# Three interleaved streams with two PSUM banks each, and state transposes by DMA in place of TensorE

**Trace summary.** How to read it: one execution, slowest core, us unless ns; L and a number is a source line. 1 busy time by engine, 2 the same in 40 slices (tenths; PEclk the granted TensorE clock), 3 DMA queues, 4 the chain that set the end, 5 groups by cost and what they waited for, 6 DMA issues and landing times.

```text
span 1164.7 us, 24662 instructions
## 1 busy us (share of the span) xinstructions
PE 1105.2 (95%) x8530; PEld 668.9 (57%) x8530; DVE 993.9 (85%) x2105; ACT 926.7 (80%) x1705; POOL 679.2 (58%) x616
## 2 busy tenths in 40 slices
PE   6799999999999999999999999999999999999885
PEld 4345666655566655556665655566555556666553
DVE  5578988898998889899888989888898988889852
ACT  2568888888888888888888888888888888888852
POOL 1125556666555666655666665566666556666654
PEclk9899999999999999999999999999999999999986
DMA  4000110101111010111101011110101111010000
GB/s 102 18 19 19 38 37 19 36 18 36 36 36 36 18 37 18 36 36 36 36 18 36 18 36 36 36 36 18 36 18 36 36 36 36 18 41 6 19 19 19
DMA packets 72174, 35.59 MB, mean 31 GB/s; under 512 B 4176, under 2 KB 71888, under 8 KB 72144
## 3 DMA queue, kind: packets, MB, share of 16 engines
q1 hardware_dynamic: 72144, 35.21, 10.7%
HBM read 26.81 MB, written 8.39 MB: 30 GB/s over the span
## 4 chain that ended last, share of the span: by engine, by line
PE 42%; issue 19%; POOL 16%; DVE 13%; ACT 8%; POOLq 0%; DVEq 0%; DMA 0%; SPq 0%; ACTq 0%
PE b_rz L839 16%; POOL state_parts L405 6%; POOL active L427 5%; PE b_p L977 4%; PE b_h L839 4%; PE b_x L839 4%; PE b_x L856 3%; POOL ln_rstd L388 2%; DVE x L713 2%; DVE ln_stats L626 2%; PE b_q L935 2%; ACT node_parts L490 2%; PE b_h L849 2%; POOL x_b L414 1%; DVE agg_parts L665 1%
## 5 line engine op out<-in xcount | busy, mean ns | idle before, releaser
L839 PE MATMUL b_rz<-agg_parts,w_agg 128*128 128x512 f16 x960 | 267.3, 381 | 6.4 <-DVE agg_parts L665 2.7
L405 POOL TENSOR_TENSOR state_parts<-state,state_parts 128x512 f16<-128x512 f32 x160 | 189.7, 1186 | 142.7 <-ACT state_parts L513 141.9
L839 PE MATMUL b_rz<-state_parts,w_state 128*128 128x512 f16 x768 | 230.7, 382 | 0.7
L427 POOL TENSOR_TENSOR active<-normed,sigm 128x512 f32<-128x512 f32 x128 | 163.1, 1274 | 87.4 <-ACT sigm L536 87.4
L497 ACT ACTIVATE rgate<-b_rz,gate_bias 128x512 f32<-128x512 f32 x160 | 109.5, 684 | 59.6 <-PE b_rz L839 59.6
L839 PEld LDWEIGHTS b_rz<-agg_parts,w_agg 128*128 128x128 f16 x960 | 89.8, 100 | 115.0 <-DVE agg_parts L665 45.2
L431 POOL TENSOR_TENSOR active_parts<-active,active_parts 128x512 f16<-128x512 f32 x128 | 153.8, 1202 | 1.4 <-ACT active_parts L540 1.4
L502 ACT ACTIVATE b_rz<-b_rz,gate_bias 128x512 f32<-128x512 f32 x160 | 105.8, 661 | 45.4 <-PE b_rz L839 45.4
L665 DVE TENSOR_TENSOR agg_parts<-b_x,agg_parts 128x512 f16<-128x512 f32 x160 | 110.3, 689 | 28.1 <-ACT agg_parts L494 23.7
L494 ACT ACTIVATE agg_parts<-b_x 128x512 f16<-128x512 f32 x160 | 95.6, 597 | 47.1 <-PE b_x L856 46.9
L839 PE MATMUL b_x<-agg_parts,w_agg 128*128 128x512 f16 x480 | 130.4, 381 | 0.0
(11 more groups left out here) (132 smaller groups left out, 2104.2 us busy)
## 6 DMA issues: line engine op xcount, KB each, us to landing
xin<-in_x_dram SPq DMA_DIRECT2D x32, 256.0 KB, 2.8
adj_in<-in_adj_dram SPq DMA_DIRECT2D x32, 256.0 KB, 2.9
xres<-in_x_dram SPq DMA_DIRECT2D x32, 256.0 KB, 3.2
out_dram<-xout SPq DMA_DIRECT2D x32, 256.0 KB, 2.4
w_in<-in_L_gnn_W_dram SPq DMA_DIRECT2D x2, 256.0 KB, 4.3
gru_in<-in_L_gnn_weight_dram SPq DMA_DIRECT2D x1, 320.0 KB, 3.4
rms_w_rows<-in_L_gnn_rms_weight_dram SPq DMA_DIRECT2D x1, 256.0 KB, 3.4
w_ih_in<-in_L_gnn_w_ih_dram SPq DMA_DIRECT2D x1, 192.0 KB, 2.8
```

The source lines that it names most:

```text
L405: pool.tensor_tensor(state_parts[s][:, LO, :], state[s][:, :], state_parts[s][:, HI, :], ALU.subtract).then_inc(h_lo[s], 1)
L427: pool.tensor_tensor(active[c][:, :], normed[c][:, :], sigm[c][:, :], ALU.mult)\
L839: ins = pe.matmul(out[:, :], w[:, wp, g * P:(g + 1) * P], parts[:, ap, :], start=(first and k == 0), stop=(last and k == len(which) - 1))
```

**Timings so far.**

| | before |
|---|---|
| median time | 1167.13 us |
| the profiled execution: its own time, its span | 1166.47 us, 1164.7 us |
| TensorE matmul (PE) busy | 1105.2 us, 95% |
| VectorE (DVE) busy | 993.9 us, 85% |
| ScalarE (ACT) busy | 926.7 us, 80% |
| GpSimd (POOL) busy | 679.2 us, 58% |
| mean busy share of the DMA queue that carries the loads and stores | 10.7% |
| granted TensorE clock, mean | 0.981 |

**Reference program.**

```python
h = relu(layernorm(x))
A = (adj != 0)
for l in range(5):                       # gated graph network
    m = h @ weight[l]
    agg = einsum('bij,bid->bjd', A, m)   # sum over neighbours
    h = gru_cell(agg, h, w_ih, w_hh, b_ih, b_hh)
x = x + h * nodemask
h = relu(layernorm(x))
agg = epsilon * h + adj @ h              # second network
h = silu(rmsnorm(agg @ W1 + b1, rms_weight))
out = x + h @ W2 + b2
```

**Change tried.** There are three streams instead of two, a third of the layers' span apart (STEP 39 and SPAN 195, so 65 offsets). Each has two PSUM banks: b_g takes r, then the state's part of n, then z, one after another, and b_a takes the aggregate and then the input's part of n. So hidden_n now waits for r to be read, and gate_z waits until hidden_n has been read. The transposes on TensorE and the copies by ScalarE out of PSUM are gone; SP issues one DMA from SBUF to SBUF per half, that transposes four 128x128 blocks of fp16, and one DMA with eight blocks for the first state of each iteration. The layers of an iteration wait for these DMAs where they waited for the copies. SP's program is unrolled; the other engines keep a loop. The stages start and end with the streams one by one as before. All offsets are new.

```diff
-STREAMS = 2
-STEP = 26
+STREAMS = 3
+STEP = 39
...
-        b_rz = [bank(f"b_rz{s}") for s in range(STREAMS)]
-        b_h = [bank(f"b_h{s}") for s in range(STREAMS)]
-        b_x = [bank(f"b_x{s}") for s in range(STREAMS)]
+        b_g = [bank(f"b_g{s}") for s in range(STREAMS)]
+        b_a = [bank(f"b_a{s}") for s in range(STREAMS)]
...
 # the order of the streams, phase j of round i
+            def phase(i, j):
+                nxt = (j + 1) % STREAMS, i + (j + 1) // STREAMS
+                late = (j - 1) % STREAMS, i - 1 if j > 0 else i - 2
+                for t in range(GAP):
+                    for age in range(STREAMS):
+                        s, n, at_t = (j - age) % STREAMS, i if age <= j else i - 1, t + GAP * age
+                        if exists(s, n):
+                            layer(s, n, at_t // STEP, at_t % STEP)
+                    if exists(*late):
+                        tail(*late, t + GAP, None)
+                    if exists(j, i - 1):
+                        tail(j, i - 1, t, i if exists(j, i) else None)
+                    if exists(*nxt):
+                        prepare(*nxt, t)
...
 # SP
+            def flip(s, part, done):
+                return sp.dma_start_transpose(node_parts[s][:, part, :].rearrange("p (g d) -> p g d", g=GRAPHS),
+                                              state_parts[s][:, part, :]).then_inc(done, 16)
+
+            def flip_first(m):
+                sp.wait_ge(node0_ready, m + 1)
+                sp.dma_start_transpose(state0_parts[:, :, :].rearrange("p a (g d) -> p (a g) d", g=GRAPHS),
+                                       node0_parts[:, :, :].rearrange("p a c -> p (a c)"))\
+                    .then_inc(state0_parts_ready, 16)
...
+                if at_layer(q, "flip_hi") and l < LAYERS - 1:
+                    sp.wait_ge(h_hi[s], LAYERS * n + l + 1)
+                    flip(s, HI, node_hi[s])
+                if at_layer(q, "flip_lo") and l < LAYERS - 1:
+                    sp.wait_ge(h_lo[s], LAYERS * n + l + 1)
+                    flip(s, LO, node_lo[s])
...
 # ScalarE
-            def copy_state0(m):
-                act.wait_ge(state0_turned, m + 1)
-                act.activation(state0_parts[:, :, :], half_view(b_q), ACT.Copy).then_inc(state0_parts_ready, 1)
-
-                if at_layer(q, "copy_hi") and l > 0:
-                    act.wait_ge(turned_hi[s], (LAYERS - 1) * n + l)
-                    act.activation(node_parts[s][:, HI, :], half_view(b_x[s])[:, HI, :], ACT.Copy)\
-                        .then_inc(node_hi[s], 1)
...
 # TensorE
-                if at_layer(q, "turn_hi") and l > 0:
-                    pe.wait_ge(h_hi[s], k - 1)
-                    turn(b_x[s], state_parts[s], HI).then_inc(turned_hi[s], 1)
...
-                if at_layer(q, "turn_lo") and l > 0:
-                    pe.wait_ge(h_lo[s], k - 1)
-                    turn(b_h[s], state_parts[s], LO).then_inc(turned_lo[s], 1)
...
-                        pe.wait_ge(node_hi[s], (LAYERS - 1) * n + l)
-                    aggregate(b_x[s], nodes, HI, edges[s])
+                        pe.wait_ge(node_hi[s], 16 * ((LAYERS - 1) * n + l))
+                    aggregate(b_a[s], nodes, HI, edges[s])
...
+                if at_layer(q, "hidden_n"):
+                    pe.wait_ge(r_ready[s], k)
+                    gate(b_g[s], w_state, NEW, old, ALL, True, True).then_inc(hn_done[s], 1)
                 if at_layer(q, "gate_z"):
-                    pe.wait_ge(r_ready[s], k)
-                    gate(b_rz[s], w_state, UPD, old, ALL, True, False)
-                    gate(b_rz[s], w_agg[l], UPD, agg_parts[s], ALL, False, True).then_inc(z_done[s], 1)
+                    pe.wait_ge(rhn_ready[s], k)
+                    gate(b_g[s], w_state, UPD, old, ALL, True, False)
+                    gate(b_g[s], w_agg[l], UPD, agg_parts[s], ALL, False, True).then_inc(z_done[s], 1)
```

More of the change, by code:

```diff
@@ L40 @@
 GRAPHS = 4
-STREAMS = 2
-STEP = 26
+STREAMS = 3
+STEP = 39
 AT_LAYER = dict(
[L46 to L53, removed]
+    hidden_r_hi=6, hidden_r_lo=8, agg_of_hi=7, agg_of_lo=8, input_r=15, input_n=19, hidden_n=20, gate_z=27,
+    agg_hi=12, sigmoid_r=20, sigmoid_z=30, tanh=29, state_hi=37,
+    agg_lo=8, reset=17, add_input=19, z_state=25, mix=26, new_state=27, edges=33,
+    state_lo=33,
+    flip_hi=22, flip_lo=27,
 )
 AT_TAIL = dict(
[L57 to L70, removed]
+    back=3, sums=24, gram=29, mean_sq=32, rows=39, chunk0=35, chunk1=44, chunk2=49, chunk3=54,
+    project0=66, project1=74, project2=77, project3=82, turn_adj=63,
+    spread1=12, spread0=23, relu1=21, sums_hi=28, copy_rows=38, sigmoid0=44, sigmoid1=47, sigmoid2=56, sigmoid3=60,
+    hi0=52, hi1=60, hi2=71, hi3=73, node_hi0=35,
+    x1=0, stats1=1, seen1=1, moments1=4, sums_lo=24, gram_prod=24,
+    mean_sq_read=26, norm0=35, norm1=38, norm2=50, norm3=52, out=83, stats0=9, seen0=12, moments0=13,
+    norm0_in=24, node_lo0=36, add_epsilon=58,
+    silu0=36, silu1=36, silu2=49, silu3=65, x1_b2=21, pow1=11, pow_ms=26, pow0=17, lo0=46,
+    lo1=51, lo2=70, lo3=70, state0=62,
+    load_adj=13, load_res=55, load_x=49, store=93, flip_first=57,
 )
@@ L80, in gnn_pair_kernel @@
     COLS = GRAPHS * N
-    ROUNDS = B // (GRAPHS * STREAMS)
+    COUNT = B // GRAPHS
+    FULL = COUNT // STREAMS
     SPAN = LAYERS * STEP
-    HALF = SPAN // 2
+    GAP = SPAN // STREAMS
     SUM_SCALE = AGG_SCALE * GRAM_SCALE
@@ L87, in gnn_pair_kernel @@
     RST, UPD, NEW = 0, 1, 2
-    assert N == P and D == P and COLS == 512 and ROUNDS > 3
+    assert N == P and D == P and COLS == 512 and SPAN == GAP * STREAMS and FULL > 3
     x_v = x.rearrange("(k g) p d -> k p g d", g=GRAPHS)
@@ L101, in sem, with sem_each @@
             return ctx.enter_context(nc.semaphore(name))
+        def sem_each(name):
+            return [sem(f"{name}{s}") for s in range(STREAMS)]
         def sem_pair(name):
-            return [sem(f"{name}{s}") for s in range(STREAMS)]
+            return [sem(f"{name}{k}") for k in range(2)]
         def buf(name, shape, dt=F32):
@@ L207, in half_view @@
[L207 to L222, removed]
+        spots = [b_g[0], b_a[0], b_g[2], b_p, b_g[1]]
+        zgate = b_g
+        zstate = b_a
+        adj_loaded, stored = sem_each("adj_loaded"), sem_each("stored")
@@ new lines, in gnn_pair_kernel @@
+        edges_ready = sem_each("edges_ready")
+        node_hi, node_lo = sem_each("node_hi"), sem_each("node_lo")
+        agg_done, agg_hi, agg_lo = sem_each("agg_done"), sem_each("agg_hi"), sem_each("agg_lo")
+        r_done, z_done, hn_done, in_done = (sem_each("r_done"), sem_each("z_done"),
+                                            sem_each("hn_done"), sem_each("in_done"))
+        r_ready, z_ready = sem_each("r_ready"), sem_each("z_ready")
+        rhn_ready, npre_ready, n_ready = sem_each("rhn_ready"), sem_each("npre_ready"), sem_each("n_ready")
@@ L224, in gnn_pair_kernel @@
+        zh_ready, nmix_ready, h_ready = sem_each("zh_ready"), sem_each("nmix_ready"), sem_each("h_ready")
+        h_hi, h_lo = sem_each("h_hi"), sem_each("h_lo")
         xin_loaded, xres_loaded = sem("xin_loaded"), sem("xres_loaded")
@@ L251, in gnn_pair_kernel @@
         hi_ready = sem("hi_ready")
[L253 to L288, removed]
-                round_of(i)
[L290 to L298, removed]
@@ new lines, in exists, with schedule, round_of @@
+        def exists(s, n):
+            return not isinstance(n, int) or 0 <= STREAMS * n + s < COUNT
+        def schedule(eng, layer, tail, prepare, unrolled=False):
+            def phase(i, j):
[12 more added lines that the diff above has]
+                        prepare(*nxt, t)
+            def round_of(i):
+                for j in range(STREAMS):
+                    phase(i, j)
+            for i in range(2):
+                round_of(i)
+            if unrolled:
+                for i in range(2, FULL):
+                    round_of(i)
+            else:
+                with eng.Fori(2, FULL) as i:
+                    round_of(i)
+            for i in range(FULL, FULL + 2):
+                round_of(i)
@@ L300, in order, with following @@
         def order(s, n):
             return STREAMS * n + s
+        def following(s, n):
+            return (s + 1, n) if s < STREAMS - 1 else (0, n + 1)
         def at(q, step):
@@ L331, in _ @@
             load_adj(1, 0)
+            load_adj(2, 0)
             sp.dma_start(w2_in[:, :, :], W2.rearrange("(c p) d -> p c d", p=P)).then_inc(params_loaded, 16)
@@ L343, in _ @@
             load_xin(1, 0)
-            def layer(s, n, l, q):
-                pass
+            def flip(s, part, done):
[6 more added lines that the diff above has]
+                    .then_inc(state0_parts_ready, 16)
+            flip_first(0)
+            def layer(s, n, l, q):
+                if at_layer(q, "flip_hi") and l < LAYERS - 1:
[4 more added lines that the diff above has]
+                    flip(s, LO, node_lo[s])
             def tail(s, n, q, nxt):
```

(115 more changed lines are left out.)

42 lines of the change are left out of this document (15 added, 27 removed).

**Forecast.** The prediction took TensorE to bound the steady state. Thirty full phases saving 1.9 us each give 57 us, less some 10 us for a longer end chain and first transpose: 1120 us, range 1090 to 1250 us.

**Outcome.** The edit saved 5.4% of the run time.

| | before | after |
|---|---|---|
| median time | 1166.89 us | 1104.15 us (1102.46 to 1105.23) |
| ratio to before | | 0.9461, 95% interval 0.9446 to 0.9476 |
| span of the profiled execution | 1164.7 us | 1102.0 us |
| TensorE busy | 1105.2 us, 95% | 1036.3 us, 94% |
| VectorE busy | 993.9 us, 85% | 967.8 us, 88% |

A forecast was written before the change was run, and what follows sets the result against it.

The forecast's parts named there:

- the gain of the steady part: Whole steady stretch: thirty full phases that each save 1.9 us give 57 us.
- the loss at start and end: Start and end of the run: a longer chain at the end and a longer first transpose cost some 10 us.
- TensorE bounds the steady part: Steady part of the kernel before: TensorE busy for 100.32 of 102 us, one iteration takes 34.0 us.
- The transposes hold it for 2.2 us per iteration: TensorE: eight halves at 0.22 us and one first state at 0.45 us go, leaving about 31.2 us of work.
- VectorE, nearly as tight: Steady part: VectorE keeps 30.7 us per iteration, so neither it nor TensorE reaches its floor; 32.1 us per iteration expected.
- The freer ScalarE stops mattering: ScalarE: it loses nine evictions per iteration and no longer matters.
- A third stream gives a layer room for a DMA of some 3 us: Layer chain: with three streams a layer may take 19.3 us instead of 13.6 us, which should hold the DMA.
- The way to a slower kernel: SP's single queue: transposes at 3.6 us one after another make an iteration about 44 us, kernel about 1450 us; a third.

The follow-up runs named there:

- the first kernel with two streams: The kernel before, keeping two streams and three banks each, with all state halves transposed by DMAs from SP and no TensorE transposes or ScalarE copies: 1327.95 us.

**Why the prediction was right.**

The main cause of the measured outcome, 1166.89 to 1104.15 us, is TensorE's time: it was busy for 98.3% of the steady part before, the DMAs took 2.2 us of transposes per iteration off it, and with as many transposes put back into the changed kernel, unread, the kernel took 1158.63 us. That is 54 of the 62.7 us. The forecast of 1120 us had this mechanism; its size came out closer than its terms, as it put the gain of the steady part 20 us too low and the loss at start and end 4 us too low.

- **TensorE bounds the steady part, 34.0 us per iteration.** Right: 34.00 us by the distance between the stores of the iterations, and in three kernels with three streams the iteration stayed within 0.3 us of TensorE's work, from 31.2 to 33.2 us. (In a fourth, whose transposes stood too early in TensorE's order, TensorE waited, and an iteration took 36.87 us for 33.6 us of work.)
- **The transposes hold it for 2.2 us per iteration, which leaves 31.2 us.** Right: 33.4 us of work before, 31.2 us after.
- **VectorE, nearly as tight, would cost 0.9 us of idle time, so 32.1 us per iteration.** Mis-sized: an iteration takes 31.53 us, and TensorE idles for 0.3 us of it. VectorE is busy for 94.7% of the steady part, 29.9 us per iteration and not the 30.7 us that were carried over from before. This is the term that makes most of the difference between the forecast 1120 us and 1104 us: 0.57 us times 31 iterations is 18 us. About half of VectorE's 0.9 us is one instruction, the mask of the adjacency, which took 0.89 us before and 0.43 us after. How much of the idle time is VectorE's was not tested.
- **The freer ScalarE stops mattering.** Right: with the transposes back on TensorE and ScalarE still free of its copies, all but 8 us of the gain was gone.
- **A third stream gives a layer room for a DMA of some 3 us.** Right, and in the orders that were run it is a condition. The DMA lands after 2.4 us, and with three streams TensorE waits 6.4 us for such DMAs in the whole run. With two streams and the same DMAs it waited 171.9 us and the kernel took 1327.95 us, slower than before; with offsets that gave the DMA more room the wait moved to the aggregate's eviction and the kernel took 1498.78 us. What the best order for two streams would reach stays open, since only these two were run.
- **What the forecast left out:** most of TensorE's idle time disappeared with the third stream and the new offsets. With as many turned blocks on TensorE as before, the kernel with three streams took 33.22 us per iteration, 0.78 us less than with two, because TensorE went from 98.3% to 99.9% busy and had 0.2 us less work by the trace, for as many matmuls. So of the 2.47 us that an iteration gained, 1.69 us go when the transposes come back; the other 0.78 us belong to the third stream, the new offsets and the freer ScalarE together. ScalarE's part seems small: three streams with the halves turned by TensorE and copied by ScalarE took 32.87 us, and with the first state's 0.45 us on TensorE too that would be 33.3 us (an estimate). Stream and offsets were not told apart.
- **Start and end would give back some 10 us, by a longer chain at the end and a longer first transpose.** About the right size, about 14 us, which is 31 times 2.47 us less the 62.7 us that are seen, but not at the end: the first store came 24 us later, and from it to the end the kernel was 10 us shorter than the steady gain accounts for. With the halves on TensorE, three streams give back 11 us by the same count (31 times 1.13 us less a span that is 24.2 us shorter), so most of it comes without the DMAs of the halves; no run took it apart further.
- **The way to a slower kernel, SP's queue serving one DMA after another at its landing time, with a third of the chance.** It did not come. The two transposes of a layer are issued 1.25 us apart while each takes 2.4 us to land, so they overlap, and nine of them hold SP's issue for about 11 us of the 31.53 us (8 x 1.19 + 1.24), where 2.4 us each would have been 22 us. (The 1450 us that the forecast gave this way lie above its range, which ended at 1250 us.) What the DMA costs is its latency, and it is paid where nothing else stands before the use, as in the first kernel with two streams.

**What to carry to other kernels.**

Where one engine is busy for 98% of the steady stretch, work that can go to an idle unit is worth most of its start-to-start time on that engine: here 2.2 us per iteration by the starts, and 1.69 us by putting it back. Price it by the distance between starts and multiply by the iterations, then take off what a deeper pipeline costs at start and end. A slower route (2.4 us by DMA for 0.22 us on TensorE plus a copy) is free only if other work stands in the in-order program between its start and its use, so moving work to a DMA and adding a stream belonged together here: three streams with the transposes back on TensorE kept 8 us of the gain, and the DMAs with two streams were a loss in both orders that were run. Before an in-order schedule is judged, look at which instruction idles at the head of the engine's queue: moving the transposes of TensorE three offsets later took a kernel with three streams from 1269.63 to 1145.24 us.

**What was not expected of the hardware.**

A transposing DMA from SBUF to SBUF isn't slow here. Its issue on SP took 1.19 us for four blocks of 128x128 fp16 (128 KB) and 1.24 us for eight (256 KB), so the issue hardly depends on the size; the landing does, 2.4 and 3.8 us at the median. The queue moved 77.19 MB in the kernel after and 35.21 MB before; by the shares of 31.2% of 1102.0 us and 10.7% of 1164.7 us the 42 MB of transposes took about 219 us of packet time on the 16 engines together, some 190 GB/s, against 35.21 MB in 125 us, some 280 GB/s, for the plain loads and stores of the kernel before. (Both are estimates from these shares; the first takes it that the plain DMAs need as much packet time after as before. With the first state alone transposed by DMA, 14.7% of 1140.5 us for 43.60 MB give 195 GB/s in the same way.)

On this the Trainium skill, page "Advanced Engine Details and Errata", section "X-Bar Transpose (TRN2)", says that transposing DMAs are as fast as regular ones, with 350 to 400 GB/s expected. By that the transposes would take up less of the queue than they did; these traces don't agree, as the transposes moved at about two thirds of the plain transfers' rate by the estimates above, and the measurement decides. It cost little here, as the queue was busy for less than a third of the time.

VectorE's mask of the adjacency, the same instruction in both kernels, changed its time with its place in the order (busy us, then mean ns), before and after:

```profile
L652 DVE TENSOR_SCALAR edges<-adj_in 128x512 f16<-128x512 f32 x32 | 28.6, 894 | 0.0
...
L662 DVE TENSOR_SCALAR edges<-adj_in 128x512 f16<-128x512 f32 x32 | 13.7, 430 | 0.0
```

Before, a GpSimd instruction ran beside it all the time (from 415.41 us to 416.35 us in one iteration, GpSimd from 414.91 to 417.37 us); after, it falls between two of them (from 602.66 to 603.07 us, GpSimd idle from 602.66 to 603.52 us). That does not explain it by itself: with the transposes on TensorE three offsets later it took 0.42 us beside a GpSimd instruction as well. The cause stays open.
